# Layer 0's query factors made one block ahead inside the block loop

### What does this kernel compute?

```python
h = jnp.maximum(_layernorm(x, axis=-1), 0.0)
anchor_adj = jnp.einsum('md,de,ne->mn', h, weight, input)      # 6144 x 6144
scores = jnp.where(adj > 0, anchor_adj, NEG_PAD)
x = x + jax.nn.softmax(scores / 0.07, axis=1) @ input
...
# layers 1 to 3, each on h = relu(layernorm(x)):
Wh = h @ W
e = leaky_relu((Wh @ a1)[:, None] + (Wh @ a2)[None, :])
x = x + softmax(where(adj > 0, e, -9e15), axis=1) @ Wh         # layer 2: elu of it
```

### What does the change do?

- The prologue makes G for block 0 alone. G for block b+1 is made inside block b: VectorE takes moments at pair 4, GpSimd the inverse root (a power and one Newton step) at its own 13th pair, VectorE the shift at pair 15, ScalarE normalises at 16, TensorE transposes at 17, ScalarE applies relu at 18, TensorE multiplies with the weight at 19, ScalarE writes the high part at 20, VectorE the low part at 22. The scratch for G and its loads are gone.
- Keys come in eight chunks of six tiles; ScalarE writes the high part, GpSimd the low part.
- Values come in four loads, x in three (block 0's rows, block 1's, the rest), placed among the adjacency loads.
- The GAT weights are loaded and prepared in blocks 2 to 4, at pair 13, one layer in each.

The diff, cut to its core (the removed prologue is in the listing above):

```diff
+KEY_CHUNK = 6
+KEY_CHUNKS = TILES // KEY_CHUNK
+VAL_LOADS = 4
+WX_BLOCK = 2
+G_STEPS = 4, 17, 19, 20, 22
...
+        h_g, hT_g = h_blk[:, 0:WA], h_blk[:, WA:2 * WA]
+        Wraw, a_row, w_dot = h_blk[:, 0:D], h_blk[:, D:3 * D], h_blk[:, 3 * D:4 * D]
...
+        def raw_keys(k):
+            n = HELD - KEY_CHUNKS + k
+            return arena[:, n * 2 * WA:(n + 1) * 2 * WA]
...
+        def g_bank(b):
+            return 7 - b % 2
...
+            def load_x(i, first, last):
+                sp.dma_start(X[:, first:last, :], x_in[:, first:last, :]).then_inc(x_in_s[i], 16)
+            def load_keys(k):
+                cols = slice(k * KEY_CHUNK * P, (k + 1) * KEY_CHUNK * P)
+                sp.dma_start(raw_keys(k), inp_t[:, cols]).then_inc(key_in[k], 16)
+            def load_values(i):
+                rows = slice(i * TILES // VAL_LOADS, (i + 1) * TILES // VAL_LOADS)
+                sp.dma_start(U0[:, rows, 0:D], inp_nat[:, rows, :]).then_inc(val_in[i], 16)
             def load_adj(m):
...
+            def load_weights(l):
+                sp.wait_ge(mT_ready, WX_BLOCK + l)
+                sp.dma_start(Wraw, w_in[1 + l]).then_inc(w_in_s, 16)
+                sp.dma_start(a_row, a_in[l].to_broadcast([P, 2 * D])).then_inc(w_in_s, 16)
+            load_x(0, 0, SUB_A)
+            sp.dma_start(w0[:, :], w_in[0]).then_inc(w0_in, 16)
+            load_keys(0)
+            load_adj(0)
+            load_keys(1)
+            load_adj(1)
+            load_x(1, SUB_A, 2 * SUB_A)
+            load_keys(2)
+            load_adj(2)
+            load_keys(3)
             for m in range(BLOCKS_A * GROUPS):
                 b, g = m // GROUPS, m % GROUPS
                 if m >= 3:
                     load_adj(m)
+                if 3 <= m < 7:
+                    load_keys(m + 1)
+                if 7 <= m < 7 + VAL_LOADS:
+                    load_values(m - 7)
+                if m == 11:
+                    load_x(2, 2 * SUB_A, TILES)
+                if WX_BLOCK <= b < WX_BLOCK + LAYERS and g == 3:
+                    load_weights(b - WX_BLOCK)
                 if m >= 5 and (m - 5) % 3 == 0:
...
+            def roots_g(b):
+                v, y, z = var[:, 0, 0:SUB_A], rstd_g[:, :], z_g[:, :]
+                pool.wait_ge(g_var, b + 1)
+                own = Tally(g_pow, (b - 1) * 4)
+                own.inc(pool.tensor_tensor(y, v, neg_half[:, :], ALU.pow))
+                own.wait(pool)
+                own.inc(pool.tensor_tensor(z, y, y, ALU.mult))
+                own.wait(pool)
+                own.inc(pool.tensor_tensor(z, z, v, ALU.mult))
+                own.wait(pool)
+                own.inc(pool.tensor_scalar(z, z, -0.5, 1.5, ALU.mult, ALU.add))
+                own.wait(pool)
+                pool.tensor_tensor(y, y, z, ALU.mult).then_inc(g_rstd, 1)
+            for k in range(KEY_CHUNKS):
+                cols = slice(k * KEY_CHUNK * P, (k + 1) * KEY_CHUNK * P)
+                pool.wait_ge(key_high, k + 1)
+                pool.tensor_tensor(key_lo[:, cols], raw_keys(k), key_hi[:, cols].bitcast(F32),
+                                   ALU.subtract).then_inc(key_split, 1)
+                if k == 3:
+                    roots_g(1)
             for n in range(STEPS_A):
                 b, t = n // PAIRS, n % PAIRS
                 if t == 0:
                     pool.wait_ge(max_spread, b + 1)
+                if t == 12 and b + 2 < BLOCKS_A:
+                    roots_g(b + 2)
...
+            def g_turn(b):
+                pe.wait_ge(g_norm, b + 1)
+                for c in range(SUB_A):
+                    mm = pe.transpose(bank(g_bank(b), WA)[:, c * P:(c + 1) * P], h_g[:, c * P:(c + 1) * P],
+                                      identF[:, :])
+                mm.then_inc(g_tr, 1)
+            def g_rows(b):
+                pe.wait_ge(g_relu, b + 1)
+                pe.matmul(bank(g_bank(b), WA), w0[:, :], hT_g, start=True, stop=True).then_inc(g_ready, 1)
             def gen(n):
                 b, t = n // PAIRS, n % PAIRS
                 if t == 0:
-                    pe.wait_ge(g_in, 16 * (b + 1))
+                    pe.wait_ge(g_made, b + 1)
+                if b == 0 and 2 * t % KEY_CHUNK == 0:
+                    pe.wait_ge(key_split, 2 * t // KEY_CHUNK + 1)
                 if n >= 2:
...
+            pe.wait_ge(w0_ready, 1)
+            g_turn(0)
+            g_rows(0)
             for n in range(STEPS_A + LAG):
+                b, t = n // PAIRS, n % PAIRS
                 if n < STEPS_A:
                     gen(n)
+                if b < BLOCKS_A - 1 and t == G_STEPS[1]:
+                    g_turn(b + 1)
+                if b < BLOCKS_A - 1 and t == G_STEPS[2]:
+                    g_rows(b + 1)
                 if n % PAIRS == 1 and PAIRS <= n < STEPS_A + PAIRS:
                     row_max_b(n // PAIRS - 1)
                 if n == LAG:
-                    pe.wait_ge(val_in, 16)
                     pe.wait_ge(wx_ready, 1)
+                if LAG <= n < LAG + PAIRS and (n - LAG) % (PAIRS // VAL_LOADS) == 0:
+                    pe.wait_ge(val_in[(n - LAG) // (PAIRS // VAL_LOADS)], 16)
                 if n >= LAG:
...
+            def g_normal(b):
+                act.wait_ge(g_shift, b + 1)
+                if WX_BLOCK <= b - 1 < WX_BLOCK + LAYERS:
+                    act.wait_ge(dve_pro, 2 * (b - WX_BLOCK))
+                for c in range(SUB_A):
+                    mm = act.activation(h_g[:, c * D:(c + 1) * D], X[:, b * SUB_A + c, :], ACT.Identity,
+                                        scale=rstd_g[:, c:c + 1], bias=shift[:, c:c + 1])
+                mm.then_inc(g_norm, 1)
+            def g_relus(b):
+                act.wait_ge(g_tr, b + 1)
+                act.activation(hT_g, bank(g_bank(b), WA), ACT.Relu).then_inc(g_relu, 1)
+            def g_high(b):
+                act.wait_ge(g_ready, b + 1)
+                act.activation(g_slot(b)[:, 0:WA], bank(g_bank(b), WA), ACT.Copy).then_inc(g_half, 1)
+            def keys_high(k):
+                cols = slice(k * KEY_CHUNK * P, (k + 1) * KEY_CHUNK * P)
+                act.wait_ge(key_in[k], 16)
+                act.activation(key_hi[:, cols], raw_keys(k), ACT.Copy).then_inc(key_high, 1)
...
+            act.wait_ge(g_var, 1)
+            act.activation(rstd_g[:, :], var[:, 0, 0:SUB_A], ACT.Sqrt).then_inc(g_std, 1)
+            g_normal(0)
+            keys_high(0)
+            g_relus(0)
+            g_high(0)
+            edges(0)
+            keys_high(1)
+            edges(1)
             for n in range(STEPS_A + LAG):
+                b, t = n // PAIRS, n % PAIRS
                 m = n // 2 + CONV_LEAD
                 if n % 2 == 0 and m < BLOCKS_A * GROUPS:
                     edges(m)
+                if b == 0 and 2 * t % KEY_CHUNK == 0 and 2 * t // KEY_CHUNK + 2 < KEY_CHUNKS:
+                    keys_high(2 * t // KEY_CHUNK + 2)
+                if b < BLOCKS_A - 1 and t == G_STEPS[0] + 12:
+                    g_normal(b + 1)
+                if b < BLOCKS_A - 1 and t == G_STEPS[1] + 1:
+                    g_relus(b + 1)
+                if b < BLOCKS_A - 1 and t == G_STEPS[3]:
+                    g_high(b + 1)
                 if n % PAIRS == 2 and PAIRS <= n < STEPS_A + PAIRS:
                     spread_max(n // PAIRS - 1)
                 if 0 <= n - LAG + 1 < STEPS_A:
...
+            def g_moments(b):
+                for c in range(SUB_A):
+                    mm = dve.bn_stats(stats[:, c, :], X[:, b * SUB_A + c, :])
+                mm.then_inc(g_stat, 1)
+                dve.wait_ge(g_stat, b + 1)
+                for c in range(SUB_A):
+                    mm = dve.bn_aggr(mv[:, 0, c, :], stats[:, c, :])
+                mm.then_inc(g_aggr, 1)
+                dve.wait_ge(g_aggr, b + 1)
+                dve.tensor_scalar(var[:, 0, 0:SUB_A], mv[:, 0, 0:SUB_A, 1], EPS, None, ALU.add).then_inc(g_var, 1)
+            def g_shifts(b):
+                if b == 0:
+                    dve.wait_ge(g_std, 1)
+                    dve.reciprocal(rstd_g[:, :], rstd_g[:, :]).then_inc(g_rstd, 1)
+                dve.wait_ge(g_rstd, b + 1)
+                dve.scalar_tensor_tensor(out=shift[:, :], in0=mv[:, 0, 0:SUB_A, 0], scalar=-1.0, in1=rstd_g[:, :],
+                                         op0=ALU.mult, op1=ALU.mult).then_inc(g_shift, 1)
+            def g_low(b):
+                dve.wait_ge(g_half, b + 1)
+                dve.tensor_tensor(g_slot(b)[:, WA:2 * WA], bank(g_bank(b), WA), g_slot(b)[:, 0:WA].bitcast(F32),
+                                  ALU.subtract).then_inc(g_made, 1)
...
+            dve.wait_ge(x_in_s[0], 16)
+            g_moments(0)
+            g_shifts(0)
+            dve.wait_ge(w0_in, 16)
+            dve.tensor_scalar(w0[:, :], w0[:, :], UNIT, None, ALU.mult).then_inc(w0_ready, 1)
             dve.memset(U0[:, :, D:E], 1.0).then_inc(wx_ready, 1)
+            def layer_weights(l):
+                dve.wait_ge(w_in_s, 32 * (l + 1))
+                own = Tally(dve_pro, 2 * l)
```

(137 more changed lines are left out.)

### What does the profiler show before the change?

The page is one execution under the profiler, slowest core; times in us unless marked ns, Lnnn a source line. Parts: engine busy times, 40 slices in busy tenths (PEclk is TensorE's granted clock), DMA queues, the critical chain, the costliest instruction groups (busy, mean ns, idle before and its releaser), DMA issues.

```text
span 2701.3 us, 49047 instructions
## 1 busy us (share of the span) xinstructions
PE 2588.9 (96%) x21434; PEld 2561.2 (95%) x21434; DVE 2186.3 (81%) x3080; ACT 742.8 (27%) x1011; POOL 666.9 (25%) x379
## 2 busy tenths in 40 slices
PE   4799999999999997999999979999999889999998
PEld 2699999999999996999999979999999889999998
DVE  5888888888888886888888868888888778888887
ACT  5565655666565653000000010111111000000000
POOL 0277767777766770000000000000000000000000
PEclk8999999999999998999999999999999989999999
DMA  6866666666666531222222222222222212222222
GB/s 253 303 216 214 206 203 197 216 217 212 203 215 208 187 109 49 76 84 83 78 77 77 77 66 71 77 77 77 77 77 77 77 59 71 71 71 86 73 71 83
DMA packets 73393, 339.03 MB, mean 126 GB/s; under 512 B 6848, under 2 KB 7888, under 8 KB 72528
## 3 DMA queue, kind: packets, MB, share of 16 engines
q1 hardware_dynamic: 73168, 335.78, 37.2%
HBM read 289.28 MB, written 46.47 MB: 124 GB/s over the span
## 4 chain that ended last, share of the span: by engine, by line
PE 91%; DVE 3%; POOL 2%; issue 2%; ACT 1%; DMA 1%; SPq 0%; POOLq 0%; DVEq 0%; ACTq 0%
PE ps L516 57%; PE ps L455 18%; PE ps L427 4%; PE ps L428 4%; PE ps L429 4%; POOL arena L360 2%; PE ps L384 1%; DVE arena L844 1%; PE ps L374 1%; ACT arena L632 1%; DMA stage<-adj_dram 0%; PE ps L446 0%; DVE stats L773 0%; DMA s_scr<-s_row 0%; DVE key_lo L763 0%
## 5 line engine op out<-in xcount | busy, mean ns | idle before, releaser
L964 DVE SCALAR_TENSOR_TENSOR arena<-arena,T,key_hi 128x768 f32<-128x768 f32 x1152 | 1142.8, 1015 | 248.8 <-PE ps L516 247.6
L516 PE MATMUL ps<-U,arena 128*128 128x129 f32 x9216 | 1036.5, 276 | 13.5 <-DVE arena L964 13.5
L516 PEld LDWEIGHTS ps<-U,arena 128*128 128x128 f32 x9216 | 1034.8, 193 | 14.2 <-issue 14.0
L360 POOL TENSOR_TENSOR arena<-arena,max_all 128x768 f32<-128x768 f32 x360 | 644.7, 1853 | 332.6 <-ACT max_all L655 332.6
L455 PE MATMUL ps<-U,arena 128*128 128x129 f32 x4608 | 572.7, 275 | 1.2 <-ACT arena L665 1.2
L455 PEld LDWEIGHTS ps<-U,arena 128*128 128x128 f32 x4608 | 564.1, 191 | 1.7 <-ACT arena L665 0.9
L516 PE MATMUL ps<-stage,arena 128*128 128x129 f32 x4608 | 519.6, 276 | 5.6 <-DVE arena L964 5.6
L516 PEld LDWEIGHTS ps<-stage,arena 128*128 128x128 f32 x4608 | 518.0, 193 | 6.1 <-issue 5.9
L844 DVE SCALAR_TENSOR_TENSOR arena<-stage,ps 128x768 f32<-128x768 uint8 x384 | 365.9, 953 | 153.6 <-PE ps L429 152.3
L855 DVE TENSOR_TENSOR ps<-ps,arena 128x768 f32<-128x768 f32 x352 | 340.1, 966 | 12.2
L648 ACT ACTIVATE stage<-stage 128x1536 uint8<-128x1536 int32 x192 | 282.6, 1473 | 218.8 <-DVE arena L844 190.9
(11 more groups left out here) (103 smaller groups left out, 735.0 us busy)
## 6 DMA issues: line engine op xcount, KB each, us to landing
stage<-adj_dram SPq DMA_DIRECT2D x192, 768.0 KB, 5.1
key_hi<-mask_scr SPq DMA_DIRECT2D x96, 1152.0 KB, 5.8
mask_scr<-stage SPq DMA_DIRECT2D x64, 576.0 KB, 6.4
arena<-s_scr SPq DMA_DIRECT2D x24, 384.0 KB, 4.4
G<-g_scr SPq DMA_DIRECT2D x14, 384.0 KB, 3.0
X<-x_dram SPq DMA_DIRECT2D x4, 768.0 KB, 9.4
arena<-keys_dram SPq DMA_DIRECT2D x1, 3072.0 KB, 17.7
g_scr<-key_lo SPq DMA_DIRECT2D x8, 384.0 KB, 2.8
```

Source lines behind the costliest of these rows:

```text
L360: pool.tensor_tensor(held(n), held(n), max_of(b).unsqueeze(1).to_broadcast([P, 2, WA]), ALU.subtract).then_inc(sub_done, 1)
L516: mm = pe.matmul(bank(2 * s + c // 3, 512)[:, (c % 3) * E:(c % 3 + 1) * E], pring[:, j % RING, c * P:(c + 1) * P], U_of[l][:, j, :], start ...
L964: dve.scalar_tensor_tensor(out=pring[:, j % RING, :].rearrange(two, h=2), in0=R[:, ds(q * WG, WG)].rearrange(two, h=2), scalar=T[:, j:j + ...
```

### How fast was the old version?

| What | Value |
|---|---|
| Median of 3 runs | 2703.78 us (2703.54 to 2704.53) |
| Profiled execution, its span | 2703.15 us, 2701.3 us |
| TensorE matmul, VectorE, ScalarE, GpSimd busy | 2588.9, 2186.3, 742.8, 666.9 us |
| Mean granted TensorE clock | 0.985 |
| TensorE busy, 0 to 20, 20 to 40, 40 to 60 us | 1.11, 13.62, 10.74 us |
| TensorE busy, 60 to 80, 80 to 100, 100 to 120 us | 13.36, 15.12, 15.15 us |
| VectorE busy, 60 to 80, 80 to 100, 100 to 120 us | 15.20, 19.62, 17.85 us |
| DMA share and rate, 80 to 100 us | 0.97, 338 GB/s |
| DMA share and rate, 120 to 180 us | 0.61, 205 GB/s |

### Did it help?

Run time stayed within half a per cent, down by 0.46%.

The changed kernel takes 2691.11 us (median of 5 runs, 2686.30 to 2692.40) against 2703.54 us before in the same series: a ratio of 0.9954, 95% interval 0.9943 to 0.9965. It is 12.4 us faster, where 28.8 us (2703.8 to 2675) were forecast. The profiled execution took 2686.30 us (span 2684.4 us), the fastest of its five.

The account below looks back on a forecast made before the run. Preparation, then VectorE's pace in block 0, were taken to bound the start, and TensorE the loop from 120 us. Sum: 2703.8 - 48 + 17 + 2 = 2675 us, 8 in 10 within 2664 to 2689 us.

Parts of the forecast that it names:

- the first scores would come at about 12 us and the first attention product at 70 us, 48 us earlier: Start of the kernel: block 0 starts once one query block and one key chunk are ready, bringing attention 48 us forward.
- making a factor inside the bound stretch would cost TensorE 1.2 us in each of fourteen blocks: Loop: three transposes (0.45 us) and one product (0.75 us) for the next block's factor, 17 us in all.
- The 2 us put down for a late row maximum: Loop: a late row maximum may cost TensorE 0.1 to 0.2 us a block, 2 us in the sum.
- VectorE, ScalarE and GpSimd get about 2, 2.5 and 1.5 us more a block, against about 11, 20 and 14 us idle: Loop blocks: estimated added work per engine, set against its idle time scaled to a block of 57 us.
- The comparison with idle time: Loop blocks: added 2, 2.5 and 1.5 us set against about 11, 20 and 14 us idle on VectorE, ScalarE, GpSimd.
- the strongest way to the other side: Loop: bursts of root and shared steps make TensorE wait 3 us in fourteen blocks, 42 us, giving 2717 us; slower: 0.05.

### Why was the prediction wrong?

The main cause: preparing the GAT weights in blocks 2 to 4. VectorE's two products of a weight with the vector a took 1.92 and 1.79 us at pair 13, where GpSimd subtracts, against 0.28 and 0.29 us in the old prologue, and TensorE waited for VectorE's lateness. With the same products moved to pair 20, where GpSimd is idle, and the weight loaded straight into its place, the kernel took 2675.14 us and not the 2690.73 us that the change as it is took beside it. That is 15.6 us, about as much as the forecast missed by (16.1 us, 2691.11 against 2675); in the traces, whose spans are 15.8 us apart, 13.6 us lie in blocks 2 to 4.

- That the first scores would come at about 12 us and the first attention product at 70 us, 48 us earlier, was right in mechanism and 2.5 us too good: 10.83 and 72.73 us, 45.5 us earlier. Block 0 became bound by its loads, the last of which it waited for until 60.45 us.
- That making a factor inside the bound stretch would cost TensorE 1.2 us in each of fourteen blocks was right: an ordinary block went from 58.67 to 59.8 us, 1.1 us, about 15 us in all. The 2 us put down for a late row maximum did not show: the factor's products explain the 1.1 us (the transposes add about 0.45 us to the 2.4 us pairs around them, the product about 0.65).
- The step that failed is "VectorE, ScalarE and GpSimd get about 2, 2.5 and 1.5 us more a block, against about 11, 20 and 14 us idle". In an ordinary block the sizes were near: VectorE's busy time went from 47.85 to 50.42 us, ScalarE's from 35.72 to 37.95, GpSimd's from 42.99 to 44.53. But the blocks of the weights had no term: in block 2 VectorE was busy for 54.80 us, 7.0 us more than before. Its share of the weights would be 0.8 us by the old prologue, and was 4.2 us. The instructions that fill the loop, which read scores or maxima from PSUM, keep their 0.95 and 0.97 us with GpSimd running. Of the new ones, the first step of the moments also kept its 0.28 us of the old prologue; but the weights' copy and products, the moments' last step (0.80 us on three columns, against 0.17 on six) and the shift (1.01 us against 0.17), all from SBUF to SBUF, were lengthened beside GpSimd's subtractions.
- The comparison with idle time failed too. In block 2, of 63.47 us, VectorE was still idle for 8.7 us, and yet TensorE waited: after the burst of 4.2 us it waited 0.84 us for the scores' buffer, and 1.99 us at the transposes, two pairs further on. With the weights at pair 8, seven pairs ahead of the shift, the second wait was gone (5.9 us in the three blocks fell to 0.2) and the kernel took 2678.61 us. The forecast named such bursts as the strongest way to the other side, but in all fourteen blocks and at 3 us; they cost TensorE time in three, at 3.7 to 5.1 us.
- A part of a wait's price is the clock: with the change traced a second time, TensorE's granted clock over the 4 us behind the wait of 2.0 us in block 3 was 0.57, and that block took 64.8 us, 1.3 us more than a block with the same wait and the full clock. This fell on one of the three blocks in one trace and on two in the other, which makes 1.3 of the 4.7 us between the spans of the two traces. With the products at pair 20, where no such wait is left, the four runs lie within 0.3 us.
- Moving the weights into block 0 brought blocks 2 and 4 back to 59.8 us, and the time to 2679.11 us, but with them block 0's row maximum came 5.5 us later. Block 3 of the traced execution took 70.7 us there, where the shift alone lasted 9.86 us beside GpSimd's subtractions and TensorE waited 8.3 us behind it.
- That the kernel with the weights at pair 20 meets the 2675 us of the forecast is in part luck. Against the kernel before, its start was 45.0 us shorter (to the row maximum of block 0) and not 48, the factors gave back 15.4 us and not 19 (17, and 2 for late row maxima), and the stretch behind the last row maximum took 1.6 us more, which had no term.

In the Trainium skill, the page "SBUF — State Buffer", section "SBUF: two separate sides", says that VectorE and GpSimd share one pair of ports as an exclusive lock: whichever starts first, a GpSimd instruction or a VectorE one in a two-port mode or with two SBUF inputs, has it for the whole instruction, and the other blocks. The rows here agree for the subtractions: beside them the products go from 0.28 to 1.8 or 1.9 us, and end just behind the end of one. They do not for GpSimd's power on three columns: in the kernel with the weights at pair 8, five products ran inside the 0.84 to 0.90 us that the profile gives it, and kept 0.28 or 0.29 us. That it is this port, and nothing else between the two engines, the runs here do not show by themselves; they show that GpSimd's subtractions are what is waited for.

### What carries over to other kernels?

Before work is moved from a prologue into a loop, take its durations from rows in which the same engines run side by side, as they will in the loop: a product of two SBUF operands that took 0.28 us alone took 1.9 us beside GpSimd's subtractions, while an instruction that read PSUM (0.95 us) did not change. Put such instructions where GpSimd is idle, and far ahead of what hangs on them; a share of busy time says nothing about either. And take the parts of a change that act only in a few blocks as a term of their own: three blocks of sixteen lost 12.5 us here in the fastest execution, and the whole change gained 12.4 us by the medians.

### What was not expected of the hardware?

- A waiting VectorE instruction does not always get its turn at the next boundary of GpSimd's instructions: a shift on three columns lasted 9.86 us, until the last of six back-to-back subtractions had ended, and a copy of 128 columns lasted 3.60 us, through the rest of the running subtraction and the whole of the next. A subtraction takes 1.83 us, and the same shift usually took 1.0 us.
- A wait of 2.0 us in TensorE, 3.7 us of work behind a wait of 0.8 to 1.0 us, was followed by 3.4 us at 1.2 GHz (granted clock 0.5) in three of the six blocks of the two traces, and by none in the other three.
